# Cross attention scored in half banks, with other PSUM banks and another order of all calls, in a decoder layer on eight cores

## The chip, the cores and the metric

The kernel runs on all 8 NeuronCores of one Trainium2 chip. Each core works on two of the sixteen sequences and never talks to another core. The metric is the device time in microseconds of the slowest core; smaller is better. TensorE (PE) runs at a granted clock of 1.2 or 2.4 GHz; in the profile's rows the granted clock is written as 0.50 or 1.00.

## The reference

One decoder layer, on `x` (16 x 100 x 256) and a context (16 x 361 x 256), all in float32:

```
x = layernorm(x + attn(x))            # 8 heads of 32, a key is kept if its score is in the row's top 10
x = layernorm(x + xattn(x, context))  # 16 heads of 16, 361 keys
x = layernorm(x + ffn(x))             # RWKV channel mix

xattn: q = x @ Wq + bq ; k, v = split(context @ Wkv + bkv)
       out = softmax(q k^T / 4) v ;  return out @ Wout + bout
ffn:   xr, xk = x mixed with the row before it
       return sigmoid(xr @ W_r.T) * (relu(xk @ W_k.T)**2 @ W_v.T)
```

The first attention also computes a gate from the mean of `x` and mixes its output with a distilled copy of it before the output projection.

## The kernel before

Everything is written by hand for the five engines: each engine has a list of calls of small helper functions, in the order in which it executes them, and the helpers wait on semaphores. So an engine never overtakes its own list, and what one call waits for holds back all calls behind it. `b` is the sequence (0 or 1), `c` is one of the two chunks of 128 of the 256 features, that is 8 heads of cross attention.

The first attention goes, for each `(b, c)`: `scores1` (PE), `top8`, `without_top8`, `next8`, `dropped` (DVE, the top 10 of each row), `scores_turned` and `drop_keys` (PE: the transposed scores, less a huge number where a key is dropped), `exp1` (ACT), `values1` (PE). The transposed scores of all four `(b, c)` use the same four banks (`TURN`), so that `scores_turned` of one waits for `exp1` of the one before. Then, for each `b`: `turn_a1`, `distil`, `out1` (PE), the first layer norm (DVE, with the power of -0.5 on POOL), `turn_norm` and `project_q2`. The keys and values of cross attention (`project_k2`, `project_v2`) need the context alone.

Cross attention needs, per sequence:

- `scores_max(b, n)`, 16 of them, one per head: the scores of 100 queries against 361 keys, into one PSUM bank of the ring `MAX` (three banks). `head_max(b, n)` on DVE reduces each to the row's maximum.
- `max_row(b, c)`: the maxima of 8 heads laid out as a row; `evac_mrow` on ACT negates them. They use a slot of the same ring.
- `scores2(b, f)`, 3 fills: transposed scores of 2 units (a unit is a chunk `c` and a third of the keys) into four banks (`FOUR`), head pair `j` in strip `j` of 32 rows of PE and in bank `j`. Per unit, the four `kt2 x qm` products (each recorded as two matmuls) are followed by four one-row products that subtract the maxima (`onesr x negm`). `exp2(b, f)` on ACT takes all four banks at once.
- `values2(b, u)`, 6 units: 8 heads each, accumulated in one bank (`OUT2`) for both chunks and both sequences. The first unit of a chunk is preceded by 4 matmuls of zeros that open the bank, and waits until `evac_oT` has read what the bank held.
- `turn_out`, `turn_a2`, `out2`, the second norm, then the channel mix (`mix_k`, `mix_r`, `mix_out`) and the third norm.

In the list of PE the maxima of sequence 1 lie between the fills and the values of sequence 0.

Of the kernel before, what the change touches and what calls it, by code (L numbers as in the profile page):

```python
# [13 lines left out]
NB = B // NCORES  # L14
# [19 lines left out]
SLOTS = 3  # L34
# [14 lines left out]
def decoder_layer(nc, x, xT, ctxT, wpack, vecs, rows, wd, wg, wgp, eye, out):  # L49
    es = ExitStack()  # L50
    with es:
# [25 lines left out]
        SPARE = 3  # L77
# [63 lines left out]
        pe2 = sb("pe2", [KEYS, SLOTS, PC, 2, 2 * S])  # L141
# [48 lines left out]
        out_done = sem("out_done")  # L190

# [24 lines left out]
        def _(pool):  # L216
# [49 lines left out]

            scaled_ident()
            gate_sigmoid()
            distil_less_one()
            gate_bias()  # L270
            token_bias(0)
            token_bias(1)
            inv_std(0, 0)
            residual(0)
            inv_std(1, 0)
            residual(1)
            inv_std(0, 1)
            inv_std(0, 2)
            inv_std(1, 1)
# [3 lines left out]
        def _(act):  # L283
# [4 lines left out]
            def evac_q1(c):  # L288
                act.wait_ge(vec_in, 16)
                act.wait_ge(q1_ps, c + 1)  # L290
                act.activation(q1[:, c].rearrange("p b s -> p (b s)"), ps[:, QK1["q1"][c], 0:NB * S], ACT.Identity,
                               bias=v(f"bq1_{c}")).then_inc(q1_ok, 1)
# [68 lines left out]
            def mix_constant(b):  # L361
                act.wait_ge(gbd_ok, NB)
                for c in range(C):
                    act.wait_ge(aT1_ok[b], c + 1)
                    act.activation(aTc[b][:, c], aT1[b][:, c], ACT.Identity, bias=gbd[:, c, b:b + 1]
                                   ).then_inc(aTc_ok[b], 1)
# [13 lines left out]
            def evac_mrow(b, c):  # L380
                act.wait_ge(mrow_ps[b], c + 1)
                slot = (HC2 + 1) * (c + 1) - 1 + b * (H2 + C)
                act.activation(negm[b][:, c], ps[:, MAX[slot % len(MAX)], 0:2 * S], ACT.Copy, scale=-1.0  # L383
                               ).then_inc(mrow_ok[b], 1)

            def exp2(b, f):
                act.wait_ge(t_ps, FILLS * b + f + 1)
                n = FILLS * b + f
                if n >= SLOTS:
                    act.wait_ge(pv2_ps, 2 * (n - SLOTS + 1))  # L390
                act.activation(pe2[:, n % SLOTS].rearrange("p j u k -> p j (u k)"), ps[0:KEYS, FOUR:FOUR + PC, 0:4 * S],  # L391
                               ACT.Exp, scale=SCALE2).then_inc(exp_ok, 1)

            def evac_oT(b, c):
                act.wait_ge(pv2_ps, UNITS * b + NK * (c + 1))
                act.activation(oT[b][:, 2 * c:2 * c + 2].rearrange("p g q -> p (g q)"),  # L396
                               ps[:, OUT2, 2 * c * S:2 * (c + 1) * S], ACT.Copy).then_inc(oT_ok[b], 1)
# [28 lines left out]
            act.dma_start(ident[:], eye).then_inc(ident_in, 16)  # L426
            load_tables()
            evac_q1(0)
            evac_s1(0, 0)
            evac_q1(1)  # L430
            half_gate_bias()
# [3 lines left out]
            gate_values()  # L435
            evac_v1()
            exp1(0, 0)
            evac_k2(0, 0)
            evac_k2(0, 1)
            mask_k2(0, 0)  # L440
            exp1(0, 1)
            evac_v2(0, 0)
            mask_k2(0, 1)
            evac_v2(0, 1)
            evac_aT1(0)
            mix_constant(0)
            exp1(1, 0)
            evac_k2(1, 0)
            evac_k2(1, 1)
            mask_k2(1, 0)  # L450
            exp1(1, 1)
            evac_x1T(0)
            round_q2(0)
            evac_v2(1, 0)
            evac_aT1(1)
            mix_constant(1)
            mask_k2(1, 1)
            evac_v2(1, 1)
            evac_mrow(0, 0)
            evac_x1T(1)  # L460
            round_q2(1)
            exp2(0, 0)
            evac_mrow(0, 1)
            exp2(0, 1)
            evac_mrow(1, 0)
            exp2(0, 2)
            evac_oT(0, 0)
            evac_mrow(1, 1)
            exp2(1, 0)
            evac_oT(0, 1)  # L470
            exp2(1, 1)
            evac_aT2(0)
            exp2(1, 2)
            evac_oT(1, 0)
            evac_x2T(0)
            evac_oT(1, 1)
            relu_k(0)
            square(0)
            tanh_r(0)
            evac_aT2(1)  # L480
            evac_x2T(1)
# [5 lines left out]
        def _(pe):  # L487
# [5 lines left out]
            def project_qk(c):  # L493
# [660 lines left out]
```

## Time and profile before

| | us |
|---|---|
| median of 3 runs | 137.34 (136.22 to 138.12) |
| profiled execution, time | 136.32 |
| profiled execution, span of its slowest core (core 3) | 134.5 |
| spans of the eight cores | 128.5, 126.3, 123.2, 134.5, 134.1, 132.5, 124.7, 129.3 |
| busy: PE, PE weight loads, DVE, ACT, POOL | 98.2, 68.9, 51.3, 33.5, 10.0 |

The time of a run is that of its slowest core, 1.8 us above that core's span from the first to the last instruction in the profiled execution. The profile page and all rows here are of core 3. PE is busy for 73% of the span and everything else for less than 40%.

### The profile page before, as it was taken

The numbers are of one execution on the slowest core, as the hardware profiler recorded it, in microseconds if no ns is written. First come the engines' busy times: TensorE is split into PE (matmuls) and PEld (weight loads), VectorE is DVE, ScalarE is ACT, GpSimd is POOL, SyncE is SP. The second block draws the span as 40 slices with busy tenths as digits, with TensorE's granted clock in tenths as the row PEclk, the third lists the DMA queues.
The fourth block names the chain that finished last, engine by engine and source line by source line (L and its number), as shares of the span: only waits on it lengthen the run. The fifth ranks groups of instructions, "written<-read, shape, count | busy, mean of one in ns | idle before, by whom it ended". The sixth has DMA issues, their size and how long they took to land.

```text
span 134.5 us, 1935 instructions; the slowest of 8 cores (123.2 to 134.5 us)
## 1 busy us (share of the span) xinstructions
PE 98.2 (73%) x734; PEld 68.9 (51%) x734; DVE 51.3 (38%) x186; ACT 33.5 (25%) x72; POOL 10.0 (7%) x35
## 2 busy tenths in 40 slices
PE   6878898959897929488999873763984868903940
PEld 2656665737575706146867732642862546502710
DVE  6214999003256312781560540520020045265041
ACT  3122304560632360001241205005035012201200
POOL 3050102200003000200000000000000010020001
PEclk9999999996899655555555555555555577785568
DMA  4799940000000000000000000000000000010001
GB/s 114 192 275 308 282 175 3 0 0 0 0 0 0 5 2 0 0 0 0 0 5 0 0 0 5 0 0 0 5 0 0 0 0 5 2 30 1 0 0 30
DMA packets 3313, 4.84 MB, mean 36 GB/s; under 512 B 408, under 2 KB 2208, under 8 KB 3176
## 3 DMA queue, kind: packets, MB, share of 16 engines
q1 hardware_dynamic: 2488, 4.38, 11.4%
q10 hardware_dynamic: 816, 0.34, 1.0%
q8 instruction: 6, 0.10, 0.3%
q14 instruction: 3, 0.02, 0.1%
HBM read 4.51 MB, written 0.20 MB: 35 GB/s over the span
## 4 chain that ended last, share of the span: by engine, by line
PE 55%; issue 13%; DVE 13%; ACT 13%; DMA 3%; POOL 2%; POOLq 0%; ACTq 0%; DVEq 0%
PE ps L667 6%; PE ps L696 6%; PE ps L727 5%; PE ps L498 4%; ACT pe L391 4%; PE ps L547 4%; DVE m L978 4%; PE ps L591 3%; PE ps L563 3%; PE ps L520 3%; DMA w<-in_wpack 3%; PE ps L678 3%; PE ps L632 2%; PE ps L616 2%; POOL rstd L261 2%
## 5 line engine op out<-in xcount | busy, mean ns | idle before, releaser
L978 DVE TENSOR_REDUCE m<-ps 100x1 f32<-100x361 f32 x32 | 15.2, 526 | 16.3 <-PE ps L667 16.3
L667 PE MATMUL ps<-kh,qh 32*100 32x362 f32 x32 | 13.5, 592 | 7.7 <-DVE m L978 4.6
L667 PEld LDWEIGHTS ps<-kh,qh 32*100 32x100 f32 x32 | 5.7, 240 | 14.2 <-issue 14.1
L696 PE MATMUL ps<-qm,kt 32*121 32x200 f32 x96 | 11.8, 573 | 0.0
L391 ACT ACTIVATE pe<-ps 121x1600 f32<-121x1600 f32 x6 | 9.0, 1502 | 8.7 <-PE ps L702 8.7
L261 POOL TENSOR_TENSOR rstd<-var,mhalf 100x1 f32<-100x1 f32 x6 | 3.3, 552 | 100.5 <-DVE var L897 100.5
L727 PE MATMUL ps<-pe,vx 121*32 121x100 f32 x192 | 9.9, 374 | 0.6 <-ACT pe L391 0.6
L727 PEld LDWEIGHTS ps<-pe,vx 121*32 121x32 f32 x192 | 7.5, 168 | 2.3 <-issue 1.3
L702 PE MATMUL ps<-negm,onesr 1*121 1x200 f32 x48 | 8.6, 629 | 0.0
L547 PE MATMUL ps<-ctx,w 128*128 128x361 f32 x16 | 8.4, 644 | 0.0
L383 ACT ACTIVATE negm<-ps 128x200 fp32r<-128x200 f32 x4 | 1.3, 337 | 26.9 <-PE ps L678 26.9
L696 PEld LDWEIGHTS ps<-qm,kt 32*121 32x121 f32 x96 | 7.1, 309 | 0.9 <-issue 0.9
L498 PE MATMUL ps<-xT_sb,w 128*128 128x200 f32 x16 | 6.0, 559 | 0.6 <-DMA w<-in_wpack 0.6
L721 PE MATMUL ps<-warm 128*32 128x200 bf16 x16 | 1.5, 350 | 6.7 <-ACT oT L396 6.7
L563 PE MATMUL ps<-w,ctx 128*121 128x256 f32 (+1 forms) x24 | 5.7, 382 | 0.6 <-ACT kt L329 0.6
L623 PE MATMUL ps<-ident,xn 100*128 100x100 f32 x8 | 2.0, 339 | 5.3 <-DVE xn L901 5.3
L498 PEld LDWEIGHTS ps<-xT_sb,w 128*128 128x128 f32 x16 | 5.0, 331 | 1.6 <-DMA xT_sb<-in_xT 1.4
L563 PEld LDWEIGHTS ps<-w,ctx 128*121 128x121 f32 (+1 forms) x24 | 4.3, 183 | 1.6 <-issue 0.7
L591 PE MATMUL ps<-v,pT 100*100 100x34 f32 x32 | 4.1, 288 | 1.4 <-ACT vx L346 1.4
L702 PEld LDWEIGHTS ps<-negm,onesr 1*121 1x121 f32 x48 | 4.9, 320 | 0.0
L938 DVE TENSOR_SCALAR drop<-s,top,lift 100x100 fp32r<-100x100 f32 x16 | 4.8, 363 | 0.1
L944 DVE RECIPROCAL rden<-ps 100x8 f32<-100x8 f32 x2 | 0.4, 208 | 11.6 <-PE ps L591 11.6
(114 smaller groups left out, 148.6 us busy)
## 6 DMA issues: line engine op xcount, KB each, us to landing
w<-in_wpack SPq DMA_DIRECT2D x5, 256.0 KB, 7.6
w<-in_wpack SPq DMA_DIRECT2D x1, 1280.0 KB, 11.9
ctx<-in_ctxT SPq DMA_DIRECT2D x2, 361.0 KB, 8.1
w<-in_wpack ACTq DMA_DIRECT2D x1, 256.0 KB, 3.6
xT_sb<-in_xT SPq DMA_DIRECT2D x1, 200.0 KB, 3.2
x_sb<-in_x SPq DMA_DIRECT2D x1, 200.0 KB
row_sb<-in_rows SPq DMA_DIRECT2D x1, 200.0 KB
out<-xn SPq DMA_DIRECT2D x2, 100.0 KB
```

Source lines behind the costliest of these rows:

```text
L261: pool.tensor_tensor(rstd[k][b][:], var[k][b][:], mhalf[:], ALU.pow).then_inc(ln[k][b], 1)
L391: act.activation(pe2[:, n % SLOTS].rearrange("p j u k -> p j (u k)"), ps[0:KEYS, FOUR:FOUR + PC, 0:4 * S], ACT.Exp, scale=SCALE2).then_inc ...
L498: last = pe.matmul(ps[:, QK1[n][c], 0:NB * S], W[n][:, i, c * P:(c + 1) * P], xT_sb[:, i].rearrange("p b s -> p (b s)"), start=(i == 0), s ...
L547: mm = pe.matmul(ps[:, K2[u], 0:SC], W["k2"][:, i, u * P:(u + 1) * P], ctx[:, b, i], start=(i == 0), stop=(i == C - 1))
L563: mm = pe.matmul(ps[0:n, V2[b][kc // 2], (kc % 2) * D:(kc % 2 + 1) * D], ctx[:, b, i, kc * KEYS:kc * KEYS + n], W["v2"][:, i], start=(i == 0),
L591: last = pe.matmul(ps[0:S, MISC1[b], h * VW1:(h + 1) * VW1], pT1[b][:, h], v1[:, b, h], start=True, stop=True)
L667: pe.matmul(ps[0:S, MAX[(max_slot(n) + b * (H2 + C)) % len(MAX)], 0:SCR], qh[b][r, c], kh[b][r, c, t], start=True, stop=True).then_inc(max ...
L696: pe.matmul(ps[0:KEYS, FOUR + j, 2 * S * u:2 * S * (u + 1)], kt2[b][r, c, kc * KEYS:(kc + 1) * KEYS], qm[b][r, c].rearrange("p t q -> p (t ...
L702: last = pe.matmul(ps[0:KEYS, FOUR + j, 2 * S * u:2 * S * (u + 1)], onesr[r, kc // 2], negm[b][r, c], start=False, stop=True)
L727: last = pe.matmul(ps[VW2 * q:VW2 * (q + 1), OUT2, g * S:(g + 1) * S], vx[b][:, kc, h], pe2[:, n % SLOTS, j, u % 2, t * S:(t + 1) * S], st ...
L938: dve.tensor_scalar(drop[b][:, h], s1[b][:, h], top2[b][:, h, TOPK - 9:TOPK - 8], lift[b][:, h:h + 1], ALU.is_lt, ALU.add).then_inc(drop_o ...
L978: dve.tensor_reduce(m2[b][:, n:n + 1], ps[0:S, MAX[slot % len(MAX)], 0:SC], AX.X, ALU.max).then_inc(max_ok[b], 1)
```

## The change

Four things change together.

- The fills of cross attention are made and read in two halves. `scores2(b, f, half)` fills two of the four banks for both units of the fill, using two of the four row strips of PE, and `exp2(b, f, half)` reads these two. `values2(b, f, half, u)` does 4 heads where a call did 8. The buffer of exponentials has 6 slots of half the size.
- Banks are shared out anew. The ring of `scores_max` has three banks for sequence 0 and two for sequence 1, three of the four `max_row` have a bank outside that ring, the last chunk of the values of sequence 1 has another bank than the first (`OUT2[1]` is 6 and 5), and the last stage of sequence 0 works in bank 7.
- The lists of all four engines are in another order: first attention of both sequences is finished ahead of the cross attention's maxima, calls of `scores_max` of sequence 1 stand in ones and twos between half fills and values, and the last stages of the two sequences alternate.
- The load of the small vectors is issued ahead of the first weights on ACT's queue, and the subtraction of the identity (which waits for a load) stands ahead of other work on POOL.

```diff
-        MAX = (4, 5, 7)
-        OUT2 = 6
+        MAX = ((4, 5, 7), (4, 5))
+        MROW = ((None, 7), (7, 4))
+        OUT2 = ((6, 6), (6, 5))
         FOUR = 0
-        MISC = (4, 0)
-        RK = (5, 1)
+        MISC = (7, 0)
+        RK = (4, 1)
...
-            def exp2(b, f):
-                act.wait_ge(t_ps, FILLS * b + f + 1)
-                n = FILLS * b + f
+            def exp2(b, f, half):
+                n = (FILLS * b + f) * HALVES + half
+                act.wait_ge(t_ps, n + 1)
...
+            act.dma_start(vec[:], vecs).then_inc(vec_in, 16)
             act.dma_start(w[:, 0:2, :, 0:P], wpack[:, 0:2, :, 0:P]).then_inc(qk_in, 16)
-            act.dma_start(vec[:], vecs).then_inc(vec_in, 16)
...
-            def scores2(b, f):
-                if b + f > 0:
-                    pe.wait_ge(exp_ok, FILLS * b + f)
+            def scores2(b, f, half):
+                n = (FILLS * b + f) * HALVES + half
+                if n >= HALVES:
+                    pe.wait_ge(exp_ok, n - 1)
...
-                    for j in range(PC):
+                    for j in range(PAIRS * half, PAIRS * (half + 1)):
                         r = slice(PAIR * j, PAIR * (j + 1))
                         pe.matmul(ps[0:KEYS, FOUR + j, 2 * S * u:2 * S * (u + 1)],
                                   kt2[b][r, c, kc * KEYS:(kc + 1) * KEYS], qm[b][r, c].rearrange("p t q -> p (t q)"),
                                   start=True, stop=False)
...
-                elif kc == 0:
-                    pe.wait_ge(oT_ok[b], c)
+                if (c, kc, half) == (1, 0, 0):
+                    if b == 0:
+                        pe.wait_ge(oT_ok[b], 1)
+                    else:
+                        pe.wait_ge(max_ok[b], H2)
```

PE, from the last `drop_keys` to the run of maxima. `pT11` is the probabilities of sequence 1, `mixT1` the input of its `out1`, `x1T0` that of `project_q2`, `kh0` that of `scores_max`. Before:

```order
L581 MATMUL ps<-nbig,drop1 100x100 x4
L623 MATMUL ps<-ident,xn0_0 128x100 x2
L591 MATMUL ps<-v1,pT11 100x34 x4
L632 MATMUL ps<-x1T0,w 128x100 x4
L591 MATMUL ps<-v1,pT11 100x34 x4
L667 MATMUL ps<-kh0,qh0 100x362
L600 MATMUL ps<-ident,a11 128x100 x2
L667 MATMUL ps<-kh0,qh0 100x362
L608 MATMUL ps<-aT11,wd_sb 128x100 x2
L667 MATMUL ps<-kh0,qh0 100x362
L616 MATMUL ps<-w,mixT1 100x256 x2
L667 MATMUL ps<-kh0,qh0 100x362 x7
```

In the changed kernel, the end of the same stretch:

```order
L621 MATMUL ps<-ident,a11 128x100 x2
L583 MATMUL ps<-w,ctx 121x256 x2
L629 MATMUL ps<-aT11,wd_sb 128x100 x2
L583 MATMUL ps<-w,ctx 121x256 x2
L644 MATMUL ps<-ident,xn0_0 128x100 x2
L637 MATMUL ps<-w,mixT1 100x256 x2
L653 MATMUL ps<-x1T0,w 128x100 x4
L583 MATMUL ps<-w,ctx 119x256 x2
L681 MATMUL ps<-kh0,qh0 100x362 x9
L691 MATMUL ps<-ident,m20 32x100 x8
```

The output projection of sequence 1's first attention (`mixT1`) and all that leads to it now stands ahead of the first `scores_max`, with value projections of the context between its steps.

PE, around the first values of sequence 1 (`vx1`). A fill is a row of `qm1,kt21` and one of `negm1,onesr` per unit. Before:

```order
L678 MATMUL ps<-ident,m21 32x100 x8
L721 MATMUL ps<-warm 32x200 x4
L727 MATMUL ps<-pe2,vx1 32x100 x16
L696 MATMUL ps<-qm1,kt21 121x200 x4
L702 MATMUL ps<-negm1,onesr 121x200 x4
L696 MATMUL ps<-qm1,kt21 121x200 x4
L702 MATMUL ps<-negm1,onesr 121x200 x4
L741 MATMUL ps<-ident,oT0 100x128 x4
L727 MATMUL ps<-pe2,vx1 32x100 x8
```

In the changed kernel, around the same place:

```order
L744 MATMUL ps<-pe2,vx0 32x100 x24
L691 MATMUL ps<-ident,m21 32x100 x8
L757 MATMUL ps<-ident,oT0 100x128 x4
L709 MATMUL ps<-qm1,kt21 121x200 x2
L716 MATMUL ps<-negm1,onesr 121x200 x2
L709 MATMUL ps<-qm1,kt21 121x200 x2
L716 MATMUL ps<-negm1,onesr 121x200 x2
L709 MATMUL ps<-qm1,kt21 121x200 x2
L716 MATMUL ps<-negm1,onesr 121x200 x2
L709 MATMUL ps<-qm1,kt21 121x200 x2
L716 MATMUL ps<-negm1,onesr 121x200 x2
L763 MATMUL ps<-ident,a20 128x100 x2
```

A pack of four products has become two packs of two, all the values of sequence 0 stand ahead of the last `max_row`, and a fill with its own work now stands between each step of sequence 0's last stage (`oT0`, `a20`).

PE, the last stage. Before:

```order
L623 MATMUL ps<-ident,xn1_0 128x100 x2
L741 MATMUL ps<-ident,oT1 100x128 x4
L761 MATMUL ps<-xk0,w 128x100 x4
L768 MATMUL ps<-w,xr0 100x256 x2
L747 MATMUL ps<-ident,a21 128x100 x2
L774 MATMUL ps<-w,ka0 100x256 x2
L753 MATMUL ps<-w,aT21 100x256 x2
L623 MATMUL ps<-ident,xn1_1 128x100 x2
L761 MATMUL ps<-xk1,w 128x100 x4
```

In the changed kernel:

```order
L757 MATMUL ps<-ident,oT1 100x128 x4
L763 MATMUL ps<-ident,a21 128x100 x2
L644 MATMUL ps<-ident,xn1_0 128x100 x2
L769 MATMUL ps<-w,aT21 100x256 x2
L777 MATMUL ps<-xk0,w 128x100 x4
L644 MATMUL ps<-ident,xn1_1 128x100 x2
L786 MATMUL ps<-w,xr0 100x256 x2
L792 MATMUL ps<-w,ka0 100x256 x2
L777 MATMUL ps<-xk1,w 128x100 x4
```

Sequence 1's steps (`oT1`, `a21`, `aT21`, `xn1_1`) stand ahead of most of sequence 0's channel mix (`xk0`, `xr0`, `ka0`); before they stood behind it.

## Rows read from the trace of the kernel before

**Rows 1.** Busy time of each engine in four stages of core 3; PEclk is the granted clock.

```profile
core 3: us, PE busy (x) PEld busy (x) DVE busy (x) ACT busy (x) POOL busy (x), PEclk, DMA share, GB/s
0.00:20.76 20.76, 17.21 (x78) 11.74 (x79) 12.09 (x63) 4.54 (x9) 3.50 (x23) 1.00 0.77 219
20.76:52.28 31.52, 25.05 (x143) 18.37 (x142) 11.44 (x52) 13.07 (x34) 3.06 (x6) 0.82 0.00 1
52.28:109.15 56.87, 43.32 (x469) 30.08 (x469) 18.48 (x44) 12.23 (x18) 1.37 (x3) 0.50 0.00 1
109.15:134.50 25.35, 12.65 (x46) 8.67 (x46) 9.33 (x30) 3.62 (x11) 2.10 (x4) 0.70 0.03 9
```

**Rows 2.** What PE waited for from 20.76 to 52.28: total, times, longest.

```profile
PE ps L667 <- ACT vx L346: 2.5, 1, 2.5
PE ps L591 <- ACT vx L346: 1.4, 1, 1.4
```

**Rows 3.** Timeline of PE, core 3: start, length, instruction, wait before it.

```profile
38.22 1.03 PE L616 MATMUL ps<-w,mixT 128*100 128x256 f32 x4
...
49.86 0.59 PE L667 MATMUL ps<-kh,qh 32*100 32x362 f32 x1 [2.53 <-ACT vx L346]
50.38 1.17 PE L608 MATMUL ps<-aT,wd_sb 128*128 128x100 f32 x4
...
52.28 2.00 PE L616 MATMUL ps<-w,mixT 128*100 128x256 f32 x4 [0.19 <-DVE mixT L957]
```

**Rows 4.** Timeline of ACT's queue, core 3: the issue of the vectors' load.

```profile
1.21 0.53 ACTq L425 DMA_DIRECT2D vec<-in_vecs  x1
```

**Rows 5.** What PE waited for from 52.28 to 109.15: total, times, longest.

```profile
PE ps L721 <- ACT oT L396: 6.7, 3, 2.4
PE ps L667 <- DVE m L978: 4.6, 7, 1.4
```

**Rows 6.** Timeline of PE, core 3: one fill; x8 is four products of two matmuls.

```profile
95.19 1.04 PE L696 MATMUL ps<-qm,kt 32*121 32x200 f32 x8
95.75 0.65 PE L702 MATMUL ps<-negm,onesr 1*121 1x200 f32 x4
96.18 0.92 PE L696 MATMUL ps<-qm,kt 32*121 32x200 f32 x8
96.62 0.65 PE L702 MATMUL ps<-negm,onesr 1*121 1x200 f32 x4
97.20 0.45 PE L741 MATMUL ps<-ident,oT 128*100 128x128 f32 x1
```

**Rows 7.** Timeline of PE, core 1: the two units of a fill at granted clock 1.00.

```profile
69.39 0.61 PE L696 MATMUL ps<-qm,kt 32*121 32x200 f32 x8
...
69.93 0.53 PE L696 MATMUL ps<-qm,kt 32*121 32x200 f32 x8
```

**Rows 8.** Busy time and granted clock in four microseconds of core 3.

```profile
64.00:68.00 4.00, 3.72 (x31) 2.82 (x31) 2.66 (x7) 1.63 (x3) 0.00 (x0) 0.50 0.00 0
```

**Rows 9.** Timelines of DVE and of ACT, core 3: five maxima, one fill's exponentials.

```profile
73.70 2.29 DVE L978 TENSOR_REDUCE m<-ps 100x1 f32<-100x361 f32 x5 [4.09 <-PE ps L667]
...
97.31 1.50 ACT L391 ACTIVATE pe<-ps 121x1600 f32<-121x1600 f32 x1 [3.88 <-PE ps L702]
```

**Rows 10.** Timeline of PE, core 3: sequence 1's last stage.

```profile
114.58 0.54 PE L747 MATMUL ps<-ident,a 100*128 100x100 f32 x2
...
116.47 1.03 PE L753 MATMUL ps<-w,aT 128*100 128x256 f32 x4
...
123.84 2.03 PE L761 MATMUL ps<-xk,w 128*128 128x100 f32 x8 [1.42 <-DVE xk L1007]
...
127.36 1.91 PE L774 MATMUL ps<-w,ka 128*100 128x256 f32 x4
```

**Rows 11.** Timeline of DVE, core 3: sequence 1's last stage.

```profile
112.53 0.42 DVE L989 TENSOR_TENSOR a<-ps,rden 100x256 f32<-100x256 f32 x1
...
119.41 0.42 DVE L996 TENSOR_TENSOR y<-ps,xres 100x256 f32<-100x256 f32 x1
```

More of the change, by code:

```diff
@@ L698, in scores2 @@
                                   start=True, stop=False)
-                    pe.wait_ge(mrow_ok[b], c + 1)
-                    for j in range(PC):
+                    if u == 0 or kc == 0:
+                        pe.wait_ge(mrow_ok[b], c + 1)
+                    for j in range(PAIRS * half, PAIRS * (half + 1)):
                         r = slice(PAIR * j, PAIR * j + 1)
@@ L787, in _ @@
             project_v1(0)
+            gate_out()
             project_v1(1)
@@ L791, in _ @@
             drop_keys(0, 0)
-            gate_out()
-            project_k2(0, 1, 0)
-            scores_turned(0, 1)
-            project_k2(0, 1, 1)
             project_v2(0, 0)
@@ new lines, in _ @@
+            scores2(0, 1, 0)
+            scores_max(1, 2)
+            scores_max(1, 3)
+            scores2(0, 1, 1)
+            scores_max(1, 4)
+            scores_max(1, 5)
+            values2(0, 0, 0, 1)
+            scores_max(1, 6)
+            values2(0, 0, 1, 0)
+            values2(0, 0, 1, 1)
+            values2(0, 1, 0, 0)
+            scores_max(1, 7)
+            scores_max(1, 8)
+            scores2(0, 2, 0)
+            scores2(0, 2, 1)
+            scores_max(1, 9)
+            scores_max(1, 10)
@@ L857, in _ @@
+            max_row(1, 0)
+            scores_max(1, 11)
+            values2(0, 1, 1, 0)
+            scores_max(1, 12)
+            scores_max(1, 13)
+            scores2(1, 0, 0)
+            scores2(1, 0, 1)
             scores_max(1, 14)
             scores_max(1, 15)
+            values2(0, 1, 0, 1)
+            values2(0, 1, 1, 1)
+            values2(0, 2, 0, 0)
+            values2(0, 2, 0, 1)
+            values2(0, 2, 1, 0)
+            values2(0, 2, 1, 1)
             max_row(1, 1)
-            values2(1, 0)
@@ L873, in _ @@
+            values2(1, 1, 0, 0)
+            scores2(1, 2, 0)
+            scores2(1, 2, 1)
+            out2(0)
+            values2(1, 1, 1, 0)
+            values2(1, 1, 0, 1)
+            values2(1, 1, 1, 1)
+            values2(1, 2, 0, 0)
+            values2(1, 2, 0, 1)
+            values2(1, 2, 1, 0)
+            values2(1, 2, 1, 1)
             turn_out(1, 0)
             turn_out(1, 1)
+            turn_a2(1)
+            turn_norm(0, 1, MISC[0], 0, x2T_ps)
+            out2(1)
             mix_k(0)
+            turn_norm(1, 1, MISC[1], 0, x2T_ps)
```

358 lines of the change are left out of this document (177 added, 181 removed).

## The prediction

> **What bounds the kernel now.** I read the stages first. Core 3, the slowest, spends 20.8 us on loads, the first projections and scores; then 31.5 us, up to `out1` of sequence 1, on the rest of the first attention; then 56.9 us of cross attention up to the last `values2`; then 25.4 us on the last stage [rows 1]. In every stage PE has the most busy time: 25.05 of 31.52 us, then 43.32 of 56.87. The reader is to see two things in those rows: what PE does not do (6.5 us, then 13.6 us), and the granted clock, which is 0.82 of 2.4 GHz in the second stage and 0.50, 1.2 GHz, all through the third. No other engine is near: DVE has 18.5 us and ACT 12.2 us in the third stage.
>
> Then the waits of PE. In the second stage two of them, 2.5 and 1.4 us, end with the copy of `vx` on ACT (L346) [rows 2], which stands behind other copies in ACT's list. In the third stage 6.7 us in three pieces are waits of the opening matmuls of a chunk's values (L721) for `evac_oT` (L396), and 4.6 us in seven are waits of `scores_max` (L667) for DVE to free a bank of the ring [rows 5]. The first kind comes from the order in ACT's list: the copy of the bank stands behind a whole fill's exponentials, 1.50 us [rows 9], and PE has nothing else in its list. The last stage is a chain of small steps; it is read below.
>
> So PE's list is the path. I build the time of the changed kernel on core 3 as PE's work in its new order, plus the waits that are left.
>
> **Start, +0.5 us.** The first projection waits for weights on ACT's queue. Another load is now issued ahead of them; the issue itself takes 0.53 us [rows 4], and the projections, the scores and all behind move by it. A gain elsewhere is bounded by nothing here: `evac_q1` gets its vector earlier, but the scores need the `k1` copy as well, which is later. POOL now waits first for a load that is one of the stage's 219 GB/s of traffic [rows 1]; PE reaches `gate_out` only at about 17 us, so I count nothing. From 20.76 the next stage starts at 21.3.
>
> **Second stage, up to the first `scores_max`.** The 25.05 us of PE in it lose the three `scores_max` (3 x 0.6 = 1.8) and gain `out1` of sequence 1. That call and the `distil` before it ran at half clock, 2.00 and 1.17 us; the same call for sequence 0, at full clock, took 1.03 [rows 3]. In the new order both stand among projections of 128 rows, which ran at full clock but for one spell, so I count 1.0 for `out1` and 0.6 less for `distil`: 25.05 - 1.8 + 1.0 - 0.6 = 23.7 us. The waits: four rounds of `scores_turned`, `drop_keys`, `exp1` now follow each other, each needing the last one's `exp1`, but `values1` and `project_v2` stand in between, and DVE has its top tens ready by then, as its list has nothing else in it. The copies of `vx` for sequence 1 are ready before the first `scores_max` but for some tenths. I leave no wait, and a bound of 3 us above. So the first `scores_max` starts at 21.3 + 23.7 = 45.0. The bound below is 3 us less, if the clock does not fall in the stage; above it is 3 us more, for the waits or a longer spell at half clock, since the four rounds are small matmuls.
>
> **Third stage, up to the last `values2`.** PE's 43.32 us lose `out1` (2.0) and gain three `scores_max` (1.8): 43.1.
>
> The halves are the edit with a price. In a fill, the four head pairs lie in four strips of PE, and the rows show that they run side by side: the eight matmuls of a unit take 1.04 us in all and the next unit begins 0.99 us after the first (95.19 to 96.18); the whole fill takes 2.0 us (95.19 to 97.20) [rows 6]. On core 1 at full clock the distance of two units is 0.54 us [rows 7]. So a unit costs its columns at the granted clock, not its instructions: it halves when the clock doubles. If that is so, a pack of two takes as long as a pack of four. A half fill then costs what a fill did, nearly 2.0 us at half clock, and six fills go from 12 to 24 us at worst. What softens it: work in other strips may begin when a half's last product has begun. The second half uses strips 2 and 3 behind strips 0 and 1, and several `scores_max` stand in the strips that the half before them left. From the rows, the last product begins 0.43 us before the fill is through (96.62 to about 97.05), and the same at each end of each half. I take 3.3 us for a fill, +1.3 each, 7.8 in all. Bounds: 0 if instructions were the limit after all, and 12 us with no overlap.
>
> The Trainium skill, in "TensorE: Matmul & The Clock Gate", Part 3, states that matmuls in different row groups run together and that a pack lasts as long as one matmul plus some 4 ns for each further tile. The trace agrees: eight matmuls in 1.04 us where a single one is recorded with 0.59 [rows 3]. By that rule the sum of this edit alone is the 12 us of the upper bound, a rule that speaks against the change.
>
> `values2` in calls of four costs nothing more in itself: a group of four heads already filled four column tiles, and a call of eight was two such groups.
>
> The waits. The 6.7 us for `evac_oT`: `OUT2` has another bank for the last chunk of sequence 1, so `evac_oT(1, 0)` is no longer in PE's way; by my reading of the two lists `evac_oT(0, 0)` is done while PE does four `scores_max` and two half fills, and `evac_oT(0, 1)` while it does `max_row` and two half fills. All three go. The 4.6 us for DVE: `scores_max` runs at 0.46 us each on DVE (2.29 us for five) [rows 9], about what PE takes for one at half clock. The first nine still stand in a row, then DVE stops for a norm that waits for POOL, so about 1.6 us stay there. For sequence 1, with two banks, they stand in ones and twos between half fills; nothing is left. With halves, `exp2` of one half (about 0.8 us, from 1.50 for both) runs under the other half's matmuls. Of the 13.6 us of idle time these two waits are 11.3; the other 2.3 are single waits for exponentials, and ahead of a `max_row`, and I count them with the rest as gone, since `values2` calls now stand ahead.
>
> Sum: 43.1 + 7.8 + 1.6 = 52.5 us. The last `values2` ends at 45.0 + 52.5 = 97.5 us.
>
> **Last stage.** It took 25.35 us [rows 1]. Two waits in turn go. From the last values to `out2` of sequence 1 passed 7.3 us (109.15 to 116.47) [rows 10]. Its own steps (bank copy, transposes, division, transposes, copy) are about 3.5 us; the rest is sequence 0 being served first: `a2` is done at 112.95 [rows 11], PE turns it at 114.58 [rows 10]. That is 3.8 us less. Then `out2` ends at 117.5 and DVE adds the residual at 119.41 [rows 11], since the third norm of sequence 0 stands ahead: 1.9 us less. Against it: the channel mix of sequence 0 now stands behind `out2` of sequence 1 and ahead of `mix_k` of sequence 1. It is 2.0 + 1.9 + 1.9 us at half clock (123.84 to 127.36 is two calls of sequence 1, the third 1.91) [rows 10], where between `out2` and `mix_k` of sequence 1 there were 4.4 us besides that wait (117.5 to 123.84, less 1.9); with the turn of the norm it takes 6.9, so +2.5. And `out2` itself at half clock is +1.0. So 25.35 - 3.8 - 1.9 + 2.5 + 1.0 = 23.2 us at half clock. This stretch is nearly unbroken 128-row work, as were the ones at full clock; if the clock rises at the channel mix, five calls of 1.9 us take half, -4.7, so 18.5. Between the ends I take 21.0.
>
> **Sum.** 97.5 + 21.0 = 118.5 us of span against 134.5, that is -16.0: start +0.5, PE's waits and half-clock work of the second and third stage, +7.8 for the halves, -4.4 in the last stage. The profiled execution took 136.32, 1.8 more than its span, and the median is 1.0 above that. So 118.5 + 1.8 + 1.0 = **121.3 us**.
>
> **Rivals.**
>
> *The halves are free (0.17).* If half packs overlap well with their neighbours, the 7.8 goes: 113.5 us. For it: neighbours are often in other strips. Against it: units of the same half follow each other in the same strips.
>
> *Full price and new waits (0.18).* The halves cost 11.4 instead of 7.8, and half of the 13.6 us of idle time is back, since each engine's new list is good only if all others keep time: 1.6 becomes 6. With 121.3 that gives 129.3. For it: 0.14 us passes at each hand-over between engines, and there are twice as many. Against it: I find each wait's cover in the lists.
>
> *The clock rises (0.03).* If fewer gaps let the clock rise in the third stage, PE's 51 us would take 26, and the stage would be bound by maxima in DVE, some 33 us: 121.3 - 19 = 102. The rows speak against it: from 64 to 68 PE was busy for 3.72 of 4.00 us, in small tiles, at 0.50 [rows 8]. The Trainium skill, "TensorE: Matmul & The Clock Gate", "Why this matters for your kernels", advises to keep TensorE continuously busy for full clock; by that rule this rival would be the forecast, and this row does not bear it out.
>
> *Slower (0.04).* One mechanism: a pack drains before the next begins, because most small calls now start at a semaphore. Then a half fill costs its two units and its last product's full length, about 2.5 us: 12 x 2.5 = 30 us against 12, +18 instead of +7.8; a `values2` call of four costs its recorded 0.6 us and 0.1 of hand-over, 24 x 0.7 = 17 against 8 us, +9; single `scores_max` 0.6 instead of 0.45, 32 x 0.15 = +5. That is 121.3 + 10 + 9 + 5 = 145 us. It decides against the change from about 19 us over the forecast (140 us); against it is that in the rows a fill begins within the recorded length of what stands before it.
>
> *The change does not do what it says (0.02).* If the order left PE waiting as long as before, at other places, and only the last stage gained, the time would be 137.3 - 4.4 + 0.5 = 133.4 to 137.
>
> **Chances and range.** The forecast has 0.56. The range reaches down to the free halves and up to the full price with new waits: 112 to 129.5 us. A measurement tells about 2%, 2.7 us, from no change. Faster by over 2% is all but the last two rivals and a little of the second: 0.92; within 2% 0.04; slower 0.04.
>
> **What would show it.** In the changed kernel's stages: PE's first `scores_max` at about 45 us with out1 of sequence 1 at 1.0 us before it; waits of the opening matmuls for `oT` gone; two units of a half 0.9 to 1.0 us apart with x4 instead of x8 at clock 0.50, which settles the price of halves; granted clock 0.50 through cross attention; last values at 97 to 98; 21 us from there to the end. I am wrong if the units of a half stand 0.5 us apart, if the clock falls early in the second stage, or if ACT, whose list is as strict, comes late with a bank copy.

## The result, and the profile after

The changed kernel took **114.01 us** (median of 4 runs, 113.77 to 115.48) against 137.31 (4 runs, 136.22 to 138.12): a ratio of 0.828, 95% interval 0.823 to 0.833. The forecast was 121.3 with a range of 112.0 to 129.5, so the time lies inside it, 7.3 us below the forecast. The profiled execution took 113.77 us with a span of 112.0 on its slowest core, again core 3. Later runs of the same kernel, on another chip, reached from 106.2 to 114.5 us; the time hangs on how long TensorE's clock stays low on the unluckiest of eight cores (below), so experiments are compared by stages on like cores as well as by medians.

The four stages of core 3 (columns as in [rows 1]), cut at the same points: first `drop_keys`, first `scores_max`, last `values2`. The last three rows cut the second stage at the clock's changes.

```profile
core 3: us, PE busy (x) PEld busy (x) DVE busy (x) ACT busy (x) POOL busy (x), PEclk, DMA share, GB/s
0.00:20.97 20.97, 14.49 (x82) 9.98 (x83) 9.44 (x46) 4.95 (x11) 4.71 (x26) 1.00 0.76 214
20.97:48.93 27.96, 26.86 (x141) 19.98 (x139) 13.66 (x68) 11.18 (x27) 1.26 (x2) 0.76 0.01 3
48.93:94.08 45.15, 44.30 (x470) 33.81 (x469) 19.29 (x45) 15.97 (x29) 1.96 (x4) 0.55 0.01 1
94.08:112.00 17.92, 10.20 (x50) 7.26 (x46) 9.85 (x30) 3.67 (x11) 2.17 (x4) 0.87 0.05 13
...
20.97:28.70 7.73, 7.16 (x58) 5.69 (x56) 7.51 (x48) 4.29 (x9) 0.00 (x0) 1.00 0.02 7
28.70:42.30 13.60, 13.60 (x50) 9.80 (x50) 2.50 (x10) 3.30 (x8) 0.00 (x0) 0.50 0.00 0
42.30:48.93 6.63, 6.11 (x36) 4.49 (x34) 3.65 (x11) 3.59 (x10) 1.26 (x2) 1.00 0.01 2
```

| core 3, us | before | forecast | after |
|---|---|---|---|
| second stage begins | 20.76 | 21.3 | 20.97 |
| first `scores_max` (after) | | 45.0 | 48.93 |
| third stage | 56.87 | 52.5 | 45.15 |
| last values | 109.15 | 97.5 | 94.08 |
| last stage | 25.35 | 21.0 | 17.92 |

The third stage of before is cut at `out1` and not at a `scores_max`; the forecast carried that over. So the first `scores_max` came 3.9 us late, the third stage won back 7.3 and the last 3.1: 6.5 us of span below the forecast.

**Start.** PE's first projection, from PE's timeline, and the issues on ACT's queue (they answer [rows 4]).

```profile
7.38 3.04 PE L518 MATMUL ps<-xT_sb,w 128*128 128x200 f32 x8 [3.46 <-DMA w<-in_wpack]
...
17.52 1.11 PE L540 MATMUL ps<-w,xT_sb 128*100 128x256 f32 x4
...
19.09 1.11 PE L540 MATMUL ps<-w,xT_sb 128*100 128x256 f32 x4
```

```profile
0.72 0.39 ACTq L438 DMA_DIRECT2D vec<-in_vecs  x1
1.15 0.46 ACTq L439 DMA_DIRECT2D w<-in_wpack  x1
```

And two rows of the kernel before from the same stretch of PE.

```profile
4.48 3.01 PE L498 MATMUL ps<-xT_sb,w 128*128 128x200 f32 x8 [0.56 <-DMA w<-in_wpack]
...
15.38 3.73 PE L520 MATMUL ps<-w,xT_sb 128*100 128x256 f32 x8
```

The projection starts 2.9 us later, for an issue of 0.4 us ahead of the weights: the price is the landing, not the issue. Yet the stage ends 0.2 us later. The same eight value projections take 2 x 1.11 instead of 3.73 us: the clock was up earlier. The column PEclk says 1.00 for both stages, but the lengths say that the matmuls ahead of about 15 us (before: 20.7 us) ran at half speed; the column is not to be trusted ahead of the first change that a trace records.

**Second stage.** PE waits for DVE twice, 1.1 us in all; these are its only named waits in the stage (they answer [rows 2]).

```profile
PE ps L602 <- DVE drop L977: 0.6, 1, 0.6
PE ps L644 <- DVE xn L939: 0.5, 1, 0.5
```

The list was as tight as forecast. What was missing is the clock: 0.50 for 13.6 us in which PE was busy for all 13.6. The page's row of the granted clock in 40 slices of 2.8 us shows it as a hole:

```profile
PEclk9999999999655559998555555555555557859997
```

**Third stage.** PE has one named wait left ([rows 5] had 6.7 and 4.6 us).

```profile
PE ps L681 <- DVE m L1017: 0.5, 1, 0.5
```

A fill with nothing beside it, sequence 1's second (it answers [rows 6]), then the first call behind it:

```profile
81.81 1.02 PE L709 MATMUL ps<-qm,kt 32*121 32x200 f32 x4
82.37 0.64 PE L716 MATMUL ps<-negm,onesr 1*121 1x200 f32 x2
82.64 1.06 PE L709 MATMUL ps<-qm,kt 32*121 32x200 f32 x8
83.19 0.68 PE L716 MATMUL ps<-negm,onesr 1*121 1x200 f32 x4
83.63 0.90 PE L709 MATMUL ps<-qm,kt 32*121 32x200 f32 x4
84.06 0.64 PE L716 MATMUL ps<-negm,onesr 1*121 1x200 f32 x2
84.63 0.59 PE L763 MATMUL ps<-ident,a 100*128 100x100 f32 x2
```

81.81 to 84.63 is 2.8 us. A pack of two does last as long as one of four (1.02 us), but there are three steps and not four: the row with x8 is half 0's second unit and half 1's first, side by side.

**Last stage.** PE's timeline (it answers [rows 10]).

```profile
94.08 0.96 PE L757 MATMUL ps<-ident,oT 128*100 128x128 f32 x4
95.85 0.39 PE L763 MATMUL ps<-ident,a 100*128 100x100 f32 x2 [0.81 <-DVE a L1028]
...
96.91 2.03 PE L769 MATMUL ps<-w,aT 128*100 128x256 f32 x4 [0.50 <-ACT aT L416]
98.73 1.81 PE L777 MATMUL ps<-xk,w 128*128 128x100 f32 x8
101.39 0.39 PE L644 MATMUL ps<-ident,xn 100*128 100x100 f32 x2 [0.86 <-DVE xn L939]
...
105.65 1.11 PE L792 MATMUL ps<-w,ka 128*100 128x256 f32 x4
```

`a2` is turned 1.8 us after the last values (before: 5.4), and from 101.4 on all runs at full clock: a call of 1.91 us in [rows 10] takes 1.11.

### The profile page after: what moved, and what is told of

Its sections match the earlier page's. It is cut to its first block, busy times and chain, and to the rows that moved or that the text cites. A ratio compares the mean times of both kernels' runs of the same rounds, so it can differ in the third digit from the quotient of the medians.

```text
span 112.0 us, 1929 instructions; the slowest of 8 cores (97.0 to 112.0 us)
## 1 busy us (share of the span) xinstructions
PE 95.9 (86%) x734; PEld 71.0 (63%) x734; DVE 52.2 (47%) x186; ACT 35.8 (32%) x78; POOL 10.1 (9%) x35
## 4 chain that ended last, share of the span: by engine, by line
PE 65%; DVE 19%; DMA 6%; issue 4%; POOL 2%; ACT 1%; POOLq 1%; ACTq 0%; DVEq 0%
PE ps L709 10%; PE ps L744 7%; PE ps L681 7%; PE ps L567 7%; DMA w<-in_wpack 6%; PE ps L518 5%; PE ps L769 4%; PE ps L612 4%; PE ps L716 3%; DVE rest L957 3%; PE ps L691 3%; DVE m L1017 3%; PE ps L653 3%; DVE top L951 2%; PE ps L602 2%
## 5 line engine op out<-in xcount | busy, mean ns | idle before, releaser
L709 PE MATMUL ps<-qm,kt 32*121 32x200 f32 x96 | 16.9, 571 | 0.0
L405 ACT ACTIVATE pe<-ps 121x800 f32<-121x800 f32 x12 | 10.0, 837 | 14.2 <-PE ps L716 14.2
L716 PE MATMUL ps<-negm,onesr 1*121 1x200 f32 x48 | 12.6, 629 | 0.0
L709 PEld LDWEIGHTS ps<-qm,kt 32*121 32x121 f32 x96 | 10.3, 310 | 1.0 <-issue 0.9
L567 PE MATMUL ps<-ctx,w 128*128 128x361 f32 x16 | 9.5, 742 | 0.0
L716 PEld LDWEIGHTS ps<-negm,onesr 1*121 1x121 f32 x48 | 7.1, 320 | 0.1
L567 PEld LDWEIGHTS ps<-ctx,w 128*128 128x128 f32 x16 | 4.4, 298 | 1.9 <-issue 1.6
L939 DVE TENSOR_SCALAR xn<-y,mv,rstd 100x256 f32<-100x256 f32 x6 | 3.7, 610 | 4.0 <-POOL rstd L274 4.0
L997 DVE SCALAR_TENSOR_TENSOR mixT<-ps,gate,aTc 128x100 f32<-128x100 f32 x4 | 1.1, 310 | 9.0 <-PE ps L629 9.0
L342 ACT ACTIVATE kt<-ps,vec 128x361 f32<-128x361 f32 x4 | 2.3, 563 | 9.4 <-PE ps L567 9.4
```

The costliest lines, as they stand in the source:

```text
L567: mm = pe.matmul(ps[:, K2[u], 0:SC], W["k2"][:, i, u * P:(u + 1) * P], ctx[:, b, i], start=(i == 0), stop=(i == C - 1))
L709: pe.matmul(ps[0:KEYS, FOUR + j, 2 * S * u:2 * S * (u + 1)], kt2[b][r, c, kc * KEYS:(kc + 1) * KEYS], qm[b][r, c].rearrange("p t q -> p (t ...
L716: last = pe.matmul(ps[0:KEYS, FOUR + j, 2 * S * u:2 * S * (u + 1)], onesr[r, kc // 2], negm[b][r, c], start=False, stop=True)
```

## The experiments

Each had the kernel before timed on the same chip: 136.59 us beside the first four, 138.22 beside the next four, 137.35 beside the last four. Four questions: what the halves cost, what the dip of the clock in the second stage costs, what each region of the order is worth, and whether the small edits carry anything.

### e1: the weights ahead of the vectors

```diff
-            act.dma_start(vec[:], vecs).then_inc(vec_in, 16)
             act.dma_start(w[:, 0:2, :, 0:P], wpack[:, 0:2, :, 0:P]).then_inc(qk_in, 16)
+            act.dma_start(vec[:], vecs).then_inc(vec_in, 16)
```

> The changed kernel with the two loads of ACT's queue back in the order of before, weights ahead of vectors. Theory A: the first projection on core 3 waited for the weights until 7.38 us instead of 4.48 because the vectors' load was put ahead of them; the whole list of PE moves by that, so this kernel is 1.5 to 3 us faster than the changed one (about 111.5 us), with the first projection at 4.5 to 5 us on the slow cores. Rival B: the landing time varies from core to core and run to run whatever the order, or other work absorbs it: 114 us, no change.

111.3 us (106.9 to 112.0, 4 runs). Core 3's first projection:

```profile
4.81 3.03 PE L518 MATMUL ps<-xT_sb,w 128*128 128x200 f32 x8 [0.90 <-DMA w<-in_wpack]
```

By core it starts at 4.4 to 6.5 us, against 4.8 to 8.2 in the changed kernel and 5.7 to 8.1 in its run f0. So the load's order costs 1 to 2 us at the start, 2.6 on core 3. In the time it doesn't show: 112.0 and 114.5 are the upper ends of the two kernels, 106.9 and 106.2 the lower ones. Cores 2 and 5 had the clock at 0.50 for 13.6 us in the second stage, and these were the slowest (109.9 and 109.2 us; the others 94 to 104).

### e2: the kernel before, with its packs in halves

PE makes each fill as two pairs of strips; all else, the exponentials too, is the kernel before.

```diff
-                for u in range(2):
+                for half in range(2):
+                  for u in range(2):
...
-                    for j in range(PC):
+                    for j in range(2 * half, 2 * half + 2):
```

> The kernel before, with one edit: within a fill PE does strips 0 and 1 for both units, then strips 2 and 3; ACT still reads all four banks at once, all banks and lists as before. Theory A (work in other strips starts beside a half's second unit): a fill goes from 2.0 to about 2.8 us, six fills +4.9, so about 142 us. Theory B (my forecast's price, only the last product overlaps): 3.3 us a fill, +7.8, 145 us. No overlap: +12, 149 us. If instructions and not columns were the limit: 137 us.

143.02 us (136.9 to 144.5, 4 runs). One run of the four, 136.9 us, was no slower than the kernel before, and has no trace. So the price is read at equal clock: from the first `scores_max` to the last values all cores of the profiled run take 66.9 to 67.6 us, and in the kernel before the cores whose clock stayed at 0.50 there take 62.1 to 62.8. That is about 5 us for six fills, 0.8 each. PE's timeline of core 1:

```profile
94.46 1.02 PE L697 MATMUL ps<-qm,kt 32*121 32x200 f32 x4
...
95.29 1.06 PE L697 MATMUL ps<-qm,kt 32*121 32x200 f32 x8
...
96.27 0.90 PE L697 MATMUL ps<-qm,kt 32*121 32x200 f32 x4
...
97.28 1.09 PE L742 MATMUL ps<-ident,oT 128*100 128x128 f32 x4
```

The same 2.8 us, without any `scores_max` near. The price of a half pack is three steps for two, and it doesn't depend on the new order.

### e3: five of six fills whole again, in the new order

```diff
-            scores2(1, 1, 0)
-            scores2(1, 1, 1)
+            scores2_whole(1, 1)
```

and so for `(0, 0)`, `(0, 2)`, `(1, 0)` and `(1, 2)`; the exponentials stay halves.

> The changed kernel with five of its six fills made as packs of four strips again (the two halves of a fill stand next to each other there, only those of fill 1 of sequence 0 are apart); ACT still reads halves. Theory A (halves overlap with each other and with scores_max): 5 x 0.8 = 4 us less for the fills, about 1.5 us of that lost again since scores_max no longer run beside a half, and a fill now waits for both halves of the exponentials of the one before: 111.5 to 114 us. Theory B (3.3 us a fill): 5 x 1.3 = 6.5 us less, 107.5 us. Rival C: the halves are what keeps PE from waiting for ACT; waits of 1 to 1.5 us come back per fill: 117 to 120 us.

104.71 us (104.2 to 105.0, 4 runs), ratio to the kernel before 0.764 [0.756, 0.773]. On core 2, nearly all at half clock, from the first `scores_max` to `turn_out(0, 0)` pass 29.4 us (47.33 to 76.71) against 31.9 (48.93 to 80.79): 2.5 us for the three whole fills in between, 0.83 each, as e2 says. Behind that came something larger. Core 2 in two stretches, columns as above, and then PE's timeline at its fifth fill:

```profile
48.55:77.00 28.45, 28.03 (x305) 20.29 (x306) 16.07 (x35) 10.93 (x21) 1.24 (x2) 0.53 0.01 1
77.00:85.00 8.00, 7.50 (x166) 5.53 (x164) 2.34 (x7) 4.36 (x9) 1.05 (x2) 0.98 0.01 2
```

```profile
77.56 0.61 PE L734 MATMUL ps<-qm,kt 32*121 32x200 f32 x8
...
78.09 0.53 PE L734 MATMUL ps<-qm,kt 32*121 32x200 f32 x8
```

The clock was back at 1.00 ahead of the last fills, where the changed kernel's core 3 waited for it until 93.5: two units stand 0.53 us apart, and `turn_out(0, 0)` to the last values take 7.2 us instead of 13.3. On the other cores it was back at 56 to 74 us. So whole fills save their steps, about 4 us for five, and the time falls by more, by the clock that comes back within the stage. Some of e3's cores had a fall of the clock in the second stage and some had none, so it is compared with e4 (below), which keeps the halves and has no such fall. Core 0 of both comes to its first `scores_max` at 46 us at full clock; e3's row, then e4's:

```profile
50.90:67.90 17.00, 16.65 (x160) 12.34 (x160) 9.61 (x20) 6.76 (x13) 0.70 (x2) 0.50 0.00 1
...
50.50:77.90 27.40, 27.04 (x292) 21.31 (x283) 13.07 (x27) 11.11 (x20) 0.97 (x2) 0.50 0.00 1
```

The clock falls at nearly the same place and comes back after 17.0 us with whole packs, after 27.4 with halves. On e3's five cores without a fall in the second stage it stood at 0.50 for 6.8 to 17.1 us of the third, on 15 of the 16 cores of e4 and g0 for 27.3. f1, with whole packs, e4's order and e1's load, has 6.8 to 23.9. So whole packs bring the clock back sooner, shown; by what mechanism is open.

### e4: the key projections spread between the rounds

In the changed kernel the four rounds (`scores_turned`, `drop_keys`, `values1`) follow each other, with three `project_k2` calls behind them. Here one of these stands in each of the last three rounds.

```diff
             scores_turned(0, 1)
+            project_k2(0, 1, 0)
             drop_keys(0, 1)
             values1(0, 0)
             scores_turned(1, 0)
+            project_k2(0, 1, 1)
             drop_keys(1, 0)
             values1(0, 1)
             scores_turned(1, 1)
+            project_k2(1, 0, 0)
             drop_keys(1, 1)
-            project_k2(0, 1, 0)
-            project_k2(0, 1, 1)
-            project_k2(1, 0, 0)
```

> The changed kernel with the key projections (128 rows, 361 columns) spread over the four rounds of scores_turned and drop_keys, where they stand behind them now. PE's work is the same. Theory A: the clock falls at 28.7 us on core 3 because the rounds are small matmuls alone; with the projections between them it falls later or for a shorter time, and the first scores_max comes 2 to 4 us earlier: 110 to 112 us. Rival B: the clock falls all the same, and nothing waited there but 0.6 us: 113.5 to 114 us.

105.01 us (104.4 to 105.9, 4 runs), ratio 0.766 [0.757, 0.776]. No core's clock fell in the second stage. From the first `drop_keys` to the first `scores_max` pass 20.2 to 21.1 us on every core, where the changed kernel's take 21.9 to 28.0. Core 3 through the stage, and PE's timeline in the rounds:

```profile
27.10:50.90 23.80, 22.39 (x159) 16.09 (x157) 11.73 (x38) 10.19 (x27) 1.84 (x4) 1.00 0.01 2
```

```profile
31.75 0.88 PE L567 MATMUL ps<-ctx,w 128*128 128x361 f32 x2
32.19 0.75 PE L602 MATMUL ps<-nbig,drop 100*100 100x100 f32 x4
...
37.63 1.40 PE L567 MATMUL ps<-ctx,w 128*128 128x361 f32 x4
```

The same four matmuls of `project_k2` took 2.66 us at 38.80 in the changed kernel, in the hole of the clock. Same work, three calls moved, and no fall in the stage on all 16 cores of the two profiled executions of this kernel (e4 and g0). The long hole alone would not show much, as it is rare: 13.6 us on one core of the changed kernel, on two of e1 and on none of the others. Falls of any length do. In the six profiled runs with the old place of these calls (the changed kernel, f0, e1, e3, f3, f5) the clock fell within the stage on 35 of 48 cores, mostly for 3.4 us; in the six with the calls between the rounds (e4, f1, g0, g1, g2, g3) on none of 48. So the falls are made by the order, shown.

What this is worth in time is less sure. In cross attention the clock stood at 0.50 for 27.3 us on 15 of these 16 cores, and for 30.7 or some 41 us on the changed kernel's eight: 39.0 to 39.5 us from the first `scores_max` to the last values against 39.6 to 39.9 or 44.6 to 45.0. A slow core of the changed kernel thus loses up to 7 us in the second stage and 5 in the third; its fastest run (f0, below) had no long hole and took 106.2 us, only 1 us more than e4's median.

### f0 and f1: the changed kernel again, and the three edits together

> The changed kernel itself once more, on this call's chip, so that the others are compared with it on the same chip. Both theories: 113.5 to 115.5 us. A time of 105 to 110 us would mean that the gains of the last call were the chip's and not the edits'.

110.17 us (106.2, 108.4, 111.9, 114.5). In the profiled one, 106.2 us, no core had the dip of 13.6 us, and the spans were 101.0 to 104.5. In all four runs of the first series the slowest core had a mean clock of 0.735 to 0.739.

f1 has the edits of e1, e3 and e4 together.

> The changed kernel with weights loaded first, the key projections between the rounds, and five fills as packs of four strips. Theory A: the three act in different stages (start, second, third), so they add: the keys take 6 to 7 us from the slowest core's second stage, the packs 2.5 us at half clock and up to 6 more where the clock then rises earlier, the load 1 to 2: 96 to 100 us. Rival B: both large gains were the same thing, a clock that rose by luck, and the slowest core still has one of the losses: 103 to 105 us.

**100.42 us** (97.2 to 101.5, 5 runs), below both kernels. From the first `scores_max` to the last values: 30 to 36 us.

### f3: the last stage in the old order

The lists of PE, DVE, ACT and POOL for the last stage in the sequence of before. In PE's:

```diff
+            turn_norm(0, 1, MISC[0], 0, x2T_ps)
             turn_out(1, 0)
             turn_out(1, 1)
-            turn_a2(1)
-            turn_norm(0, 1, MISC[0], 0, x2T_ps)
-            out2(1)
             mix_k(0)
-            turn_norm(1, 1, MISC[1], 0, x2T_ps)
             mix_r(0)
+            turn_a2(1)
             mix_out(0)
+            out2(1)
+            turn_norm(1, 1, MISC[1], 0, x2T_ps)
```

> The changed kernel with the last stage (after the last values of sequence 1 on PE, after the last exponentials on ACT, after the maxima on DVE, and the matching two calls on POOL) in the order of before. Theory A (the forecast's term): sequence 1 waits its turn again, 3.8 and 1.9 us, less what the channel mix in front of it cost, 2.5: about 3 to 6 us slower, 117 to 120 us. Rival B: the last stage became shorter only because the clock rose in it (7.4 us shorter in all), the order is worth nothing: 114 us.

119.26 us (114.2 to 121.7, 5 runs). From the last values to the end of the last norm: 22.9 to 23.6 us by core, against 14.3 to 16.6 in f0. The waits of PE in it, core 4:

```profile
PE ps L644 <- DVE xn L939: 5.8, 2, 4.3
PE ps L777 <- DVE xk L1046: 1.8, 2, 1.4
```

The order is worth 7.5 us there, by the stage. Part of that comes through the clock: behind the last values and ahead of the run's final fall, f3's core 0 had it at 0.50 for 10.2 us, f0's core 0 for 6.9 and f0's core 1 not at all.

### f5: the kernel before with the new second stage

All lists up to the first `scores_max` in the new order; fills, banks and what follows as before.

```diff
...
-            for n in range(3, 10):
+            project_q2(0)
+            project_v2(1, 2)
+            for n in range(0, 10):
                 scores_max(0, n)
```

> The kernel before, with the new order of all four engines up to the first scores_max only, and the two calls of the key masks that this moves; whole fills, old banks, old order from there on. Theory A: the second stage's idle time of 6.5 us and the half-clock out1 and distil go, so the run is 5 to 9 us faster than before, 128 to 132 us. Rival B: what comes sooner there waits later, at the evac_oT waits and in the last stage: 135 to 137 us.

125.49 us (122.1 to 125.7, 4 runs), 12.7 less than the kernel before. Its third stage, the cross attention of before, keeps its waits, core 3:

```profile
PE ps L721 <- ACT oT L396: 6.7, 3, 2.4
PE ps L667 <- DVE m L976: 3.1, 5, 0.7
```

So of the 28 us between the kernel before and f0, 12.7 are the second stage's order (with what its clock gives the next), 7.5 the last stage's, and the 8 that are left halves, banks and order of the third stage. The fastest run of each (134.2 before, 122.1 for f5, 114.2 for f3, 106.2 for f0) gives nearly the same: 12.1 and 7.9 of 28.0.

### g0 to g3: four small questions on the mended kernel

> The changed kernel with the eight-matmul key projections spread between the four rounds of the first attention, as before in e4, here as the base for the two runs beside it. Both theories: 104 to 106 us, and the clock at 1.00 without a dip from about 10 to 27 us up to about 41 to 51 us on all cores.

106.33 us (105.9 to 106.5, 4 runs): e4 repeats, again without a dip.

> The kernel of all three edits (f1, 100.4 us), and the five fills that it makes whole are read by one exponential each, as before, instead of two: 1.50 us once against 2 x 0.84. Theory A (halves pay on ScalarE: the values of a half can begin when only its own half is exponentiated, so a whole read makes the next fill and the first values wait some 0.7 us longer each, where TensorE comes to them early): +2 to +4 us, 102.5 to 104.5. Rival B (values stand far enough behind their fill, so only the 0.18 us less of ScalarE per fill is seen): 99.5 to 101.

99.98 us (97.6 to 102.2, 4 runs) against f1's 100.42: in the time nothing. In the trace two waits of `values2` for exponentials are there that f1's lacks, core 4:

```profile
PE ps L769 <- ACT pe L414: 0.8, 1, 0.8
PE ps L774 <- ACT pe L414: 0.5, 1, 0.5
```

f1 has one of 0.3 us. From the first `scores_max` to the last values this core takes 36.6 us, f1's core 1 35.6, both with the clock at 0.50 for 23.9 us of it. So halves save about 1 us on ScalarE, A's mechanism at half of A's size, against 5 us that they cost on TensorE at half clock. This rests on two cores.

g2:

```diff
-        OUT2 = ((6, 6), (6, 5))
+        OUT2 = ((6, 6), (6, 6))
...
-                    if b == 0:
-                        pe.wait_ge(oT_ok[b], 1)
-                    else:
-                        pe.wait_ge(max_ok[b], H2)
+                    pe.wait_ge(oT_ok[b], 1)
```

> The kernel of g0, and the values of both chunks of sequence 1 share one bank again, so that the opening matmuls of the second chunk wait for the copy of the first on ScalarE, as before the change. Theory A (the new order of TensorE and ScalarE has the copy done nearly in time by itself, and the own bank hides a rest): +0.5 to +1.0 us over g0. Rival B (the own bank is what took this wait of 2.2 us away): +2.0 to +2.5 us. Rival C (nothing): within 0.3 us.

105.71 us (104.8 to 110.8, 4 runs). One wait more, core 3:

```profile
PE ps L736 <- ACT oT L410: 0.5, 1, 0.5
```

That is A's lower end in the stage and C in the time. The bank of its own hides half a microsecond; the other 6 us of the three waits in [rows 5] went with the order.

g3:

```diff
                 c, t, j = n // HC2, n // PC % 2, n % PC
+                if b == 1:
+                    j = (j + 2) % PC
...
+                h = n if b == 0 else n // PC * PC + (n + 2) % PC
```

> The kernel of g0, and the maxima of sequence 1 are taken in the strip of rows two further on, so that those beside a half fill stand in the half fill's own strips instead of the other two; every head is still taken once, in another order, and the result is the same. Theory A (a half fill costs 2.8 instead of 3.3 us because maxima and the other half run beside it in other strips): the third stage is longer by 1 to 3 us. Rival B (each call takes its own columns whatever strip it is in, only the second half's beginning overlaps): within 0.5 us of g0.

105.47 us (103.1 to 105.9, 4 runs). From the first fill to sequence 1's last `max_row` core 0 takes 21.1 us, g0's 21.0. That is B's number, but the run can't refute A, since the edit doesn't do what its expectation says. A maximum between two halves is always in the strips of one of them, so the shift only trades one neighbour for the other; and at the fill ahead of the last `max_row` it takes the maxima out of the half's strips. There g3's core 0 starts them beside the second half's last unit, and g0's core 0 behind it:

```profile
70.42 0.57 PE L711 MATMUL ps<-qm,kt 32*121 32x200 f32 x2
70.42 0.54 PE L683 MATMUL ps<-kh,qh 32*100 32x362 f32 x2
```

```profile
68.24 0.90 PE L709 MATMUL ps<-qm,kt 32*121 32x200 f32 x4
...
69.11 0.51 PE L681 MATMUL ps<-kh,qh 32*100 32x362 f32 x2
```

What maxima beside halves are worth stays open.

## Why the prediction was right, and where it missed

**Right.** What bounded the kernel and what would bound it: PE's list. The named waits of [rows 2] and [rows 5] went, as argued; the `out1` of sequence 1 runs at full clock (1.11 us); the clock stays at 0.50 through nearly all of cross attention; a pack of two lasts as long as one of four. The rival of free halves came closest to the time, at 113.5, but for a reason that was not its own: the halves cost 5 us, shown by e2 and again by e3. That the time fell into the range is in part luck: the second stage came out 4.3 us over its forecast, the start, the third and the last stage 0.3, 7.4 and 3.1 us under theirs.

**Start, forecast +0.5, measured +0.2, by two misses.** The term named the issue (0.5 us) and left out the landing: the weights arrive late and the projection starts 2.9 us later (e1). The clock, up some 5 us earlier, gave that back in the same stage. The sum counted neither.

**Second stage, forecast 23.7, measured 27.96.** The waits were right (none but 1.1 us). The failed step is "both stand among projections of 128 rows, which ran at full clock but for one spell": four rounds of small matmuls stand ahead of those, and the clock fell at 28.7 us, as the fourth round began, for 13.6 us. The bound of 3 us above for "a longer spell at half clock" named the cause and was too narrow by 1.3 us. Without the hole the stage takes 20.2 to 21.1 us (e4), so 23.7 was high for full clock: the 25.05 us that it started from already held half-clock work of the kernel before. The hole cost core 3 some 7 us, and the two misses partly cancel.

**Halves, forecast +1.3 a fill, measured +0.8.** The term let two halves of 2.0 us overlap by 0.7; they overlap by a whole step, 1.2 us, as the second half's first unit runs beside the first half's second. Six fills: 4.9 instead of 7.8. The Trainium skill, "TensorE: Matmul & The Clock Gate", Part 3, has matmuls in different row groups run together; the row of x8 in 1.06 us agrees, and it holds across calls as well as inside one.

**Third stage, forecast 52.5, measured 45.15.** 2.9 of the 7.3 us are the halves, 0.7 the idle time that stayed (0.9 instead of 1.6). The other 3.7 are PE's own work: 43.1 was the busy time before, moved over as it stood, while 44.30 less 4.9 for halves is 39.4. Most of it shows in the stretch from the first fill to the last values, which both kernels do at half clock; core 3 before, then after, columns as in [rows 1]:

```profile
64.59:109.15 44.56, 33.72 (x431) 24.60 (x430) 12.43 (x29) 11.55 (x16) 0.09 (x1) 0.50 0.00 1
...
58.95:94.08 35.13, 35.13 (x429) 28.57 (x428) 11.09 (x26) 13.94 (x24) 0.72 (x2) 0.51 0.01 1
```

The calls are the same but for 18 `scores_max` before and 16 after. 33.72 less 2 x 0.5 is 32.7, and 35.13 less 4.9 for halves is 30.2: the same work takes 2.5 us less at the same clock. So the failed step is that busy time was carried over to another order. It held the ends of packs that stood alone at the edge of a wait, which a call in an unbroken list covers: in the kernel before a single `scores_max` is recorded with 0.59 us at 56.20 and two in a row with 1.02 at 57.28. How much of the 2.5 us is such ends and how much is maxima running beside halves, which g3 failed to price, no run parts. The rest, about 1.2 us, lies ahead of the first fill, where the first 3.7 us ran at full clock.

The rival of the rising clock took 33 us of maxima on DVE as the stage's floor, but the 32 maxima at its 0.46 us are 15. f1's core 0, at 0.50 for only 6.8 us of the stage, took 30.6 us with PE busy for 28.5: PE's list still bounds it.

**Last stage, forecast 21.0, measured 17.92.** The steps at half clock gave 23.2, those with the clock up 18.5, and a middle was taken. The clock was up for 93.5 to 96.9 and from 100.3 on, so the end with the clock up is what came, within 0.6 us. The text had argued for it ("nearly unbroken 128-row work") and then took the middle without a row for it. That the order carries the gain, in part through the clock, is shown by f3.

**Slowest core.** The sum followed core 3 and took one core for the time. Its misses were of both signs, and the one for the second stage is not a property of core 3: on other runs other cores had the hole. A sum that left the hole out would have forecast a time near the best run (114.0 less 7; measured 106.2), not the median.

## What to carry to other kernels

Price a split pack by steps, not by halves: two half packs in a row cost three steps for two wherever their strips differ. Before gathering small matmuls to close gaps, look at what TensorE's clock does behind such a stretch, and try calls with full rows between them: here that took all falls out of the stage, and 4 to 9 us off the slowest core by medians (105.0 and 106.3 against 110.2 and 114.0), though only about 1 us against the changed kernel's fastest run. For work that ends with its slowest core, read the clock of every core; and take busy time over to another order only less the ends that stood alone at waits.

## What was not expected of the hardware

- The clock fell with PE busy: 7.16 of 7.73 us ahead of the fall at 28.7, and 13.60 of 13.60 while it stayed at 0.50, part of that in full 128-row projections.
- Fall and rise come at other times on each core of a run: in the changed kernel the clock was back at 1.00 ahead of the last values at 72.3 us on core 0 and at 93.5 on core 3, for spans of 97.0 and 112.0 us with the same instructions.
- With a load of 12 KB issued 0.4 us ahead of them, 256 KB of weights landed 6.2 us after their issue instead of 4.0 (core 3 of the changed kernel and of e1). By core it varies: 3.6 to 6.9 us in the changed kernel and f0 (median 5.6), 3.5 to 5.8 in the kernel before and e1 (median 4.0).
